# First layer's mixing: who normalises the chunks, VectorE or ScalarE

### Which function is being tuned?

```python
h = _L0_tok_ref(x, L0_tok_W, L0_tok_b)                 # strided 3x3 convolution, 8 x 3136 x 192
h = h + _L0_attn_ref(_layernorm(h), ...)               # the stage of this change
h = h + _L0_ffn_ref(_layernorm(h), ...)
h = h + _L1_attn_ref(_layernorm(h), ...)
h = h + _L1_ffn_ref(_layernorm(h), ...)

def _layernorm(x, axis=-1, eps=1e-05):
    m = jnp.mean(x, axis=axis, keepdims=True)
    v = jnp.var(x, axis=axis, keepdims=True)
    return (x - m) / jnp.sqrt(v + eps)

def _L0_attn_ref(x, W_qkv, W_proj, b_proj, temp):
    ...
    q = q / jnp.linalg.norm(q, axis=1, keepdims=True)
    k = k / jnp.linalg.norm(k, axis=1, keepdims=True)
    attn = jnp.einsum('bnhd,bnhe->bhde', q, k) * temp   # d x d over all tokens
    attn = jax.nn.softmax(attn, axis=-1)
    y = jnp.einsum('bhde,bnhe->bnhd', attn, v).reshape(b, n, c)
    return y @ W_proj + b_proj
```

### Which lines change?

VectorE's part of the convolution (`conv_normal`) writes one more small tile per quad, `nbias0` = -mean/deviation. In the mixing stage ScalarE writes `xh` as Identity(hc * rs + nbias0), pair by pair, each pair behind its copy of the pair before into `xT`; the first quad is normalised ahead of the loop. VectorE's loop keeps the additions and the statistics.

```diff
+        nbias0 = sb("nbias0", [T, NC])
...
-        dA = Steps(sem("vector_conv"), "stat agg keep rstd")
+        dA = Steps(sem("vector_conv"), "stat agg keep rstd nbias")
...
-                with act.Fori(0, NQ) as i:
-                    xt_out(b * (TPASS * NQ) + i)
+                def first_normal(i, p):
+                    q = b * (TPASS * NQ) + i
+                    act.wait_ge(S["turned"], 2 * q + p + 1)
+                    hold(act)
+                    for c in (2 * p, 2 * p + 1):
+                        m = A(xh[:, c, :], one(ch(hc, i, c)), ACT.Identity, scale=ch(rs[0], i, c),
+                              bias=ch(nbias0, i, c))
+                    m.then_inc(S["xh_ready"], 1)
+
+                act.wait_ge(dA.sem, dA.value(b * NQ + NQ - 1, "nbias"))
+                for p in range(2):
+                    first_normal(0, p)
+                with act.Fori(0, NQ - 1) as i:
+                    for p in range(2):
+                        pair_out(b * (TPASS * NQ) + i, p, p)
+                        first_normal(i + 1, p)
+                xt_out(b * (TPASS * NQ) + NQ - 1)
...
                 settle(dA, g, "rstd")
                 hold(dve)
+                dA.mark(stt(ch(nbias0, i, 0, 4), ch(mv[0], i, 0, 4)[:, :, 0], -1.0, ch(rs[0], i, 0, 4), ALU.mult, ALU.mult),
+                        "nbias")
                 for c in range(4):
                     m = ts(xg[:, c, :], one(ch(hc, i, c)), one(ch(mv[0], i, c)[:, :, 0:1]), ch(rs[0], i, c),
                            ALU.subtract, ALU.mult)
...
-                two_ahead(lambda i: normalise(b * (TPASS * NQ) + i, i, 0, x=hc), mixed, last=first_normal)
+                with dve.Fori(0, NQ - 1) as i:
+                    mixed(i, lambda: None)
+                mixed(NQ - 1, first_normal)
```

### What does the profiler show before the change?

How to read it: one execution, slowest core, us unless ns; L and a number is a source line. 1 busy time by engine, 2 the same in 40 slices (tenths; PEclk the granted TensorE clock), 3 DMA queues, 4 the chain that set the end, 5 groups by cost and what they waited for, 6 DMA issues and landing times.

```text
span 5428.1 us, 145852 instructions
## 1 busy us (share of the span) xinstructions
PE 4669.1 (86%) x54254; PEld 3783.2 (70%) x54254; DVE 2848.7 (52%) x8133; ACT 1823.7 (34%) x4162; POOL 1544.2 (28%) x2206
## 2 busy tenths in 40 slices
PE   6989879897989969898798979899698978888698
PEld 6678757775677857787576856778577866776476
DVE  4345655565545654555555655466545655555432
ACT  1323333343323433333233333243333332344211
POOL 0123312241224411332123412243113322244244
PEclk8989979997999979998799979999699988989699
DMA  3001001000110001000010001100010100100233
GB/s 140 20 14 31 20 8 48 28 25 14 32 31 27 18 14 53 19 26 20 11 46 27 25 14 32 31 27 18 14 54 19 30 19 27 36 1 1 69 104 85
DMA packets 124659, 173.28 MB, mean 32 GB/s; under 512 B 6565, under 2 KB 116258, under 8 KB 122018
## 3 DMA queue, kind: packets, MB, share of 16 engines
q1 hardware_dynamic: 117794, 155.18, 9.4%
q0 software_dynamic: 6528, 13.51, 0.9%
HBM read 123.45 MB, written 45.23 MB: 31 GB/s over the span
## 4 chain that ended last, share of the span: by engine, by line
PE 59%; issue 18%; DVE 10%; POOL 7%; ACT 3%; DVEq 1%; DMA 1%; POOLq 0%; ACTq 0%; SPq 0%
PE PS L626 10%; PE PS L456 7%; PE PS L644 7%; PE PS L480 4%; PE PS L448 4%; PE PS L965 3%; PE PS L802 3%; PE PS L846 2%; POOL U L2023 2%; PE PS L975 2%; PE PS L828 2%; PE PS L748 2%; POOL qk L1984 2%; POOL U L2027 2%; PE PS L698 1%
## 5 line engine op out<-in xcount | busy, mean ns | idle before, releaser
L626 PE MATMUL PS<-xT,W 96*128 96x448 f32 x1344 | 559.1, 576 | 34.2 <-DVE U L1552 29.1
L1006 ACT ACTIVATE xT<-PS 96x448 f32<-96x448 f32 x560 | 289.0, 536 | 631.1 <-PE PS L448 625.1
L626 PEld LDWEIGHTS PS<-xT,W 96*128 96x128 f32 x1344 | 270.5, 203 | 292.0 <-issue 282.7
L480 PE MATMUL PS<-W,xs 128*112 128x192 f32 x2240 | 418.8, 338 | 44.7 <-issue 18.6
L1941 POOL TENSOR_TENSOR hc<-hc,W 112x768 f32 x112 | 202.7, 1810 | 887.9 <-DVE xh L1358 887.9
L644 PE MATMUL PS<-W,U 128*112 128x192 f32 x2688 | 450.2, 328 | 0.7 <-ACT U L1058 0.7
L644 PEld LDWEIGHTS PS<-W,U 128*112 128x112 f32 x2688 | 434.0, 177 | 3.5 <-ACT U L1058 1.8
L1058 ACT ACTIVATE U<-PS,W 128x448 f32<-128x448 f32 x336 | 213.1, 634 | 655.1 <-PE PS L626 655.1
L1710 DVE TENSOR_TENSOR U<-PS,W 112x336 f32<-112x336 f32 x896 | 391.9, 499 | 61.6 <-PE PS L802 52.2
L448 PE MATMUL PS<-W,xh 112*96 112x112 f32 x2240 | 347.4, 295 | 88.5 <-DVE xh L1358 75.2
L1721 DVE TENSOR_TENSOR U<-PS,cq 112x384 f32<-112x384 f32 x448 | 183.9, 452 | 443.0 <-PE PS L846 442.7
(11 more groups left out here) (288 smaller groups left out, 8783.4 us busy)
## 6 DMA issues: line engine op xcount, KB each, us to landing
xs<-xin SPq DMA_DIRECT2D x112, 560.0 KB, 4.1
U<-packed SPq DMA_DIRECT2D x16, 1440.0 KB, 6.2
rows<-h SPq DMA_DIRECT2D x56, 343.0 KB
out<-U SPq DMA_DIRECT2D x56, 336.0 KB, 2.9
W<-wi SPq DMA_DIRECT2D x16, 576.0 KB, 5.0
hc<-wo_e SPq DMA_DIRECT2D x16, 576.0 KB, 5.8
W<-packed SPq DMA_DIRECT2D x1, 5472.0 KB, 15.6
W<-packed SPq DMA_DIRECT2D x1, 3840.0 KB, 13.9
```

Source lines behind the costliest of these rows:

```text
L480: m = mm(o, xs[:, p, plane, (2 * j + row) * OUTW:(2 * j + row + 2) * OUTW], conv_w[:, tap, :], start=tap == 0, stop=tap == TAPS - 1, skip_ ...
L626: m = mm(PS[:, 2 + f % 4, 0:4 * T], halves["fc1"][:, k, f * 128:(f + 1) * 128], xT[:, k, :, :].rearrange("p c t -> p (c t)"), start=k == 0 ...
L1006: A(xT[:, :, 2 * p:2 * p + 2, :], bank(bk, DH, 4 * T).rearrange("p (k c t) -> p k c t", k=2, c=2), ACT.Copy).then_inc(S["xt_ready"], 1)
```

### What were the times without the change?

| | before |
|---|---|
| time, median of 3 runs | 5421.66 us (5419.1 to 5459.97) |
| the profiled execution: time, span | 5429.9 us, 5428.1 us |
| PE busy | 4669.1 us, 86% |
| DVE busy | 2848.7 us, 52% |
| ACT busy | 1823.7 us, 34% |
| POOL busy | 1544.2 us, 28% |
| chain that ended last | PE 59%, issue 18%, DVE 10%, POOL 7%, ACT 3% |

### Did it help?

New time over old: 0.9962, so close to no change.

Over 20 runs each, the change takes 5420.09 us (median; 5392.84 to 5449.98) and the kernel before 5439.65 us (5419.1 to 5482.8). The ratio is 0.9962, with a 95% interval of 0.9945 to 0.998: 0.4% faster, about 20 us.

A forecast was written before the change was run, and what follows sets the result against it. VectorE was taken to set the pace of the mixing loop. From 5422 us, 43 us saved over eight images and 4 us charged for the added instruction gave 5383 us, 0.7% less, 8 times in 10 between 5366 and 5413.

The forecast's parts named there:

- The starting point: Time of the kernel before from which the forecast subtracted its gain: 5422 us.
- VectorE set the pace of the mixing loop: Mixing loop: normalisations, 1.24 us a quad, leave VectorE; a quad falls from 4.74 to 3.8 us, 0.94 us less.
- Five quads of an image: Mixing loop: five quads of each image wait for VectorE and each gets 0.94 us shorter, 4.7 us an image.
- 0.7 us an image ahead of the loop: Before the mixing loop: ScalarE writes the first normalised pair early, cutting TensorE's 1.32 us wait by about 0.7 us.
- 4 us for the added VectorE instruction: Convolution: 56 small instructions of about 0.18 us, 10 us of VectorE, mostly hidden behind TensorE; 4 us charged.
- the next stage ... should keep what it is given: After the mixing stage: the next stage, led by TensorE, should keep the time gained; no size given.

### Why was the prediction right about the loop and wrong in its time?

The forecast was 5383 us, 39 us less than the 5422 us it started from, within 1%. Measured were 5420 us and a gain of 20 us. "Within 1%" held; the time lies outside the range of 5366 to 5413. Of the 37 us between forecast and measured time, 18 are the starting point, 11 an overestimated gain in the mixing stage, and some 14 a lower TensorE clock, which the forecast did not reckon with; that these add up to 43 shows how rough the split is.

**The starting point.** The 5422 us were the median of three runs; 20 runs give 5439.65. Some 18 of the 37 us of the miss are this; it has nothing to do with the change. The runs of this kernel spread by 1% with the granted clock.

**VectorE set the pace of the mixing loop, and taking 1.24 us of normalising a quad off it shortens the quad: right.** A quad is four chunks of 112 tokens, and an image has seven. The forecast had 3.8 us a quad instead of 4.74; measured are 3.71 and 3.93 in turn. ScalarE's four activations take 0.53 us each, as the forecast took them from the second attention's (ns min/median/max):

```profile
L1046 ACT ACTIVATE xh<-hc,nbias,rs x224: 531/535/547, 113.1 to 4519.5; 112x192 f32 x96, 112x192 f32<-112x192 f32 x16
```

The Trainium skill, ScalarE: Activation LUTs, section "What ACT_TABLE_LOAD costs", gives for an ACTIVATE on this chip 186 ns and 0.833 ns a column, and some 93 ns more for each pointer operand. For 192 columns with scale and bias as pointers that is, by this page, an estimate of 532 ns; the trace agrees (531 to 547 ns).

**"Five quads of an image", 4.7 us: slightly mis-sized.** The six intervals between an image's quads became shorter by 0.08, 0.68, 1.02, 0.79, 1.02 and 0.43 us in turn, 4.0 us. The last interval had not been 4.74 before but 4.37. The quads stop at 3.8 on average and not at TensorE's own 3.64 mostly because VectorE's small copy of the statistics waits for GpSimd's bias addition: 0.17 us alone, up to 1.43 us here. Written as a reduction it took 0.16 us always, and from the second quad on the quads took 3.65 to 3.72 us on average. The Trainium skill, SBUF — State Buffer, section "Who interferes with whom", says that a copy of VectorE can take the port pair that it shares with GpSimd, and that a reduction never contends on this chip; both measurements agree.

**0.7 us an image ahead of the loop: wrong size.** It was 0.3 us. TensorE no longer waits for a normalised pair, but its turn still starts only 0.97 us behind the start of the matrix's copy (1.28 before), as it waits for that copy, which takes 0.55 us. The tail from the last quad to the feed-forward part grew by 0.3 us, which the forecast did not have. The stage lost 32 us where 43 were forecast.

**4 us for the added VectorE instruction: not settled.** It takes 0.16 us. Added alone to the kernel before it cost 5 us at equal clock (each run moved to a mean granted clock of 0.900), but in that run the mixing stages, where it doesn't stand, had become 7 us longer, with a fall of the clock in seven of eight of them. Taken out of the convolution, and worked out once per image ahead of the mixing, it gave nothing back. A last attention of one image takes 316 to 320 us in both kernels when the clock is 0.94.

**That the kernel keeps what the mixing stage gives it ("the next stage ... should keep what it is given"): this step failed, and it is the main cause of the missing gain.** The next stage, the feed-forward part, did keep it, but the last attention did not: a lower granted clock took back about 14 us. At equal clock the change is 29 us faster, an estimate good to some 8 us, and close to the 32 us of the mixing stage; but its mean granted clock is 0.900 (32 runs) where the kernel before has 0.9033 (29 runs), at 4.2 us for each 0.001. That leaves 15 us; measured were 20 us in one session and 12 in another. TensorE's busy time rose by 24.5 us between the profiled executions, with the same number of instructions, and the time at 1.2 GHz in the last attentions rose from 346 to 414 us, as the clock fell for 10 us or more in five of the first seven images instead of two; that stretched them by 23 us. The forecast put the clock at nothing, without a reason: it counted instructions and waits only.

That the clock takes part of the gain back is shown. What in the change lowers it is not. Moving the bias instruction out of the convolution does not cure it (0.8995), and neither does a pause of 4.5 us ahead of each image's mixing, which gives the change's image the length that it had lost (with it in both kernels the change stays lower, 0.8966 against 0.9004). The gap was there also when 13 products of zeros an image, put ahead of the feed-forward part, raised both clocks (0.9098 against 0.9147). Since the bias instruction alone, which does no mixing work, lowered the clock too (0.8985), and since its falls came in the mixing loop while the change's came in the last attention, I suspect that small shifts of the timing suffice and that the kernel before happened to sit well among its neighbours; no run isolates that. Not tried: a kernel before whose timing alone is shifted by some tenths of a microsecond, in several steps.

### What carries over to other kernels?

Where runs of one kernel spread by a per cent and follow the granted clock, start from many runs, and compare two kernels stage by stage and by their clock as well as by their time: here a stage that became 32 us shorter made the kernel 20 us faster. After a change, look at the time at the lower clock in stages that it does not touch. There, small changes elsewhere can weigh more than the change itself: 13 products of zeros an image, ahead of the feed-forward part, made both kernels 1.0 to 1.3% faster, but they only paid for themselves where they stand, and the gain came in the last attention, for a reason that is not shown. Such a gain is to be measured, not forecast, and it may go with the next edit. A small VectorE copy in a loop in which GpSimd is busy may be worth writing as a reduction; here that took 0.2 us off a quad but only 0.4 us off an image's stage, and nothing off the measured time.

### What did the runs show of the hardware that was not expected?

- Adding useless TensorE work to each image (4.25 us where it ran at full clock, 5.7 us or more where the clock fell under it) took 58 us off the kernel before (5444.67 to 5386.46 us in one session) and, beside the same runs, brought the change to 5373.52 us. The first feed-forward products behind it took 9.21 us and not 12.63, but the net gain stands in the last attention, 57 us over the eight images.
- In the image shown of the kernel before, the clock was 0.50 from 2610 to 2623 us, in the last steps ahead of the mixing, where TensorE was busy for 6.1 of 13 us. It rose in the first two quads of the mixing (0.72 from 2623 to 2634 us) and stayed at 1.00 to 2656 us. The Trainium skill, TensorE: Matmul & The Clock Gate, Part 1, "What's actually happening", says that the throttled state is the default and that activity releases it, and this stretch agrees.
- The clock fell for 13.7 us in a stretch of the last attention of one kernel and stayed at 1.00 in the same stretch of the other, although TensorE had waited in both for the same engines, 0.83 and 0.71 us.
- A copy of 112x8 on VectorE took from 0.17 to 1.43 us, depending on a GpSimd addition of 1.81 us under way.
- One and the same stage of some 5,200 matmuls took 310 us at a granted clock of 0.96, 316 at 0.94 and 334 at 0.89.
